# Softmax sums of an attention kernel taken on ScalarE from the score chunks, with a log-sum shift, and the last batch dispatched in two half steps

## The edit

- The score chunks get a second reader: after VectorE's maximum, ScalarE takes exp(score - max) of the chunk with its row sum (512 more activations of 128x512 with accumulation); the output itself is not used. The score bank is free only then. One Ln per quad of 16 chunks and a subtraction give `-max - ln(sum)`, which takes the place of `-max` in the two extra rows of the second product. So `p_t` comes out normalised.
- Gone: the products with ones, GpSimd's additions, Ln and Exp of the sums at 128x512, and VectorE's scaling of the head; gamma and the residual are applied in one VectorE operation from the bank.
- The factor 1/sqrt(dq) goes into the norm of the queries.
- Moved from ScalarE: `xn` (2 a batch), `xn4` (2), `k_hi` (2) to GpSimd, `n0` to `n3` (4) to VectorE; `k_lo` (2) from VectorE to GpSimd. `q_hi` is made by a norm straight from `x`, no longer copied.
- The dispatch of the last batch is cut into two steps of one half (128 rows) each, with 8 sends each; `rows` and `slot_i` have 3 buffers, not 2.
- All tables are new: `PREPARE` 64 to 68, `LEAD` 5 to 6, `WEIGHTED` 6.75 to 5.5, GpSimd's `send` from 63 to 42.75 (one every 2 slots; 38.25 for batch 14 and 31.75 for batch 15, one every slot).

```diff
-GPSIMD = {"rstd": 5.5, "res0": 9.25, "res1": 10.25, "lat_rstd": 25, "rstd2": 28.75, "rstd4": 38}
+GPSIMD = {"rstd": 2.5, "res0": 6.5, "res1": 8.25, "k_hi0": 17, "k_hi1": 20.5, "lat_rstd": 20.5, "rstd2": 27.5, "rstd4": 37.25, "xn0": 3, "xn1": 4.75, "xn40": 37.5, "xn41": 38, "k_lo0": 21.75, "k_lo1": 23.25}
-GPSIMD_OUT = {"rstd": 14.25, "send": 63}
+GPSIMD_OUT = {"rstd": 2, "send": 42.75}
+GPSIMD_NEXT = {"rstd": 4.5, "send": 38.25}
+GPSIMD_LAST = {"rstd": 18.5, "send": 31.75}
+SEND_STEPS = 2, 1, 1
-WEIGHTED = 6.75
-LEAD = 5
+WEIGHTED = 5.5
+LEAD = 6
...
+    for s in range(B + 1):
+        ks = halves_of(s, B)
+        origin = SLOTS * min(s + 1, B) - (SLOTS // HALF if ks == (0,) else 0)
+        n = max(0, min(2, s - B + 3))
+        table, step = dispatch[n], SEND_STEPS[n]
...
+            def score_chunk(n):
+                step, h = divmod(n, H4)
+                quad, c = divmod(step, C)
+                if c == 0 and h == 0 and quad >= 2:
+                    w.wait_ge(log_sum_ok, quad - 1)
+                w.wait_ge(score_max, n + 1)
+                e.activation(weights[n % 2][:, :], psum[2 + n % NSCORE][:, :], ACT.Exp, bias=max_col[quad % 2][:, h, c:c + 1],
+                             accum_out=sum_col[quad % 2][:, h, c:c + 1]).then_inc(free[2 + n % NSCORE], 1)
...
-                e.activation(p_t[step % 2][:, h, :], psum[n % 2][:, :], ACT.Exp, scale=SCALE).then_inc(free[n % 2], 1)
+                e.activation(p_t[step % 2][:, h, :], psum[n % 2][:, :], ACT.Exp).then_inc(free[n % 2], 1)
...
+                if what == "ln":
+                    for i in range(NSCORE):
+                        w.wait_ge(free[2 + i], scores_before(i, C * H4 * (quad + 1)))
...
+                    e.activation(log_col[quad % 2][:, :, :], sum_col[quad % 2][:, :, :], ACT.Ln).then_inc(log_sum_ok, 1)
...
-                    e.activation(sum_sb[:, :], bank[:, :], ACT.Ln).then_inc(done, 1)
...
-                    e.activation(sum_sb[:, :], sum_sb[:, :], ACT.Exp, scale=-1.0).then_inc(inv_ok, 1)
...
+                if what == "shift":
...
+                    e.tensor_tensor(shift[quad % 2][:, :, :], max_col[quad % 2][:, :, :], log_col[quad % 2][:, :, :],
+                                    ALU.subtract).then_inc(shift_ok, 1)
```

More of the change, by code:

```diff
@@ new lines @@
+GPSIMD_OUT = {"rstd": 2, "send": 42.75}
+SYNC_OUT = {"out": 15.75}
+VECTOR_TAIL = {"add": 2}
+TENSOR_MAX = {"max": 2.5}
+SCALAR_MAX = {"ln": 0.75, "max": 2.75}
+VECTOR_MAX = {"shift": 1, "max_lo": 4.5}
+SYNC_MAX = {"max": 7.75}
+SUMS = 0.75
+TENSOR_NEXT = {"x0": 10.75, "x1": 18, "route": 20.75, "place": 22.25}
+SCALAR_NEXT = {"x0": 10.5, "x1": 16.25, "exp": 19.5}
+VECTOR_NEXT = {"stats0": -0.25, "stats1": 3.25, "rows0": 6.5, "rows1": 14.25, "peak": 20.5, "top0": 20.5, "top1": 20.5, "top2": 22, "place0": 22, "place1": 22.25, "place2": 25}
@@ L104, in schedule @@
             out.append((n - AHEAD, 1, ("score", n)))
-        if "add" in core and n // H4 % C == 1:
-            out.append((n + 1, 2, ("add", n)))
+        if "total" in core:
+            out.append((n - AHEAD + SUMS, 1, ("score", n)))
         if "weighted" in core and n % H4 == 0:
@@ L113, in schedule @@
         out += [(SLOTS * b - PREPARE + o, 4, ("prep", b, what)) for what, o in prepare.items()]
-        for what, o in dispatch.items():
-            for n in range(HALF * dims["TOPK"] if what == "send" else 1):
-                out.append((SLOTS * (b + 1) + o + n, 5, ("disp", b, what, n)))
+    for s in range(B + 1):
[3 more added lines that the diff above has]
+        table, step = dispatch[n], SEND_STEPS[n]
+        for what, o in table.items():
+            if what[-1] in "01" and what[:-1] in ("x", "stats", "rows") and int(what[-1]) not in ks:
+                continue
+            if what == "out" and ks == (0,):
+                continue
+            for n in range(len(ks) * dims["TOPK"] if what == "send" else 1):
+                out.append((origin + o + n * step, 5, ("disp", s, what, n)))
     return [(at, ev) for at, _, ev in sorted(out, key=lambda x: x[:2])]
@@ L128, in bank_stage @@
         what = "b" + what[1]
-    elif ev[0] == "tail" and what[:4] == "sums":
-        what = "sums"
     elif ev[0] == "tail" and what == "max_lo":
         what = "max"
+    elif ev[0] == "tail" and what != "max":
+        return None
     elif ev[0] == "disp" and what in ("peak", "exp"):
@@ L180, in build @@
         if stage and stage not in use:
-            i = min((read_last[i], taken[i], i) for i in range(3))[2]
-            use[stage] = 5 + i, taken[i]
+            i = min((read_last[i], taken[i], i) for i in range(NSHARE))[2]
+            use[stage] = 8 - NSHARE + i, taken[i]
             taken[i] += 1
@@ L208, in build @@
         out_in = [sem(f"out_in{i}") for i in range(NX)]
-        sent = [sem(f"sent{i}") for i in range(2)]
+        sent = [sem(f"sent{i}") for i in range(NROW)]
         pool_ready = sem("pool_constants_ready")
@@ L282, in build @@
         ones = sb("ones", [P, P])
-        rows = [sb(f"row{i}", [P, HALF, ROW]) for i in range(2)]
-        slot_i = [sb(f"slot_i{i}", [P, HALF, TOPK], I32) for i in range(2)]
+        rows = [sb(f"row{i}", [P, HALF, ROW]) for i in range(NROW)]
+        slot_i = [sb(f"slot_i{i}", [P, HALF, TOPK], I32) for i in range(NROW)]
         def A(name, shape, dt=F32):
@@ L316, in build @@
         max_col = [A(f"max_col{i}", [P, H4, C]) for i in range(2)]
+        sum_col = [A(f"sum_col{i}", [P, H4, C]) for i in range(2)]
+        log_col = [A(f"log_col{i}", [P, H4, C]) for i in range(2)]
+        shift = [A(f"shift{i}", [P, H4, C]) for i in range(2)]
+        weights = [A(f"weights{i}", [P, T]) for i in range(2)]
         max_hi = A("max_hi", [H4 * C, P], F32R)
@@ L401, in build, with scores_before @@
         U = 2 * NEXP
-        full_a = [BC * B // 2] * 4 + [0] + taken
+        def scores_before(i, n):
+            return (n + NSCORE - 1 - i) // NSCORE
+        full_a = [BC * B // 2] * 2 + [scores_before(i, BC * B) for i in range(NSCORE)] + [0] + taken
         def sent_before(b):
-            return 16 * HALF * TOPK * (b // 2)
+            return 16 * HALF * TOPK * (b // NROW)
         def halves(t):
@@ L462, in stacks_free @@
                     w.wait_ge(full[1], n // 2)
[L463 to L464 removed]
+                    for i in range(NSCORE):
+                        w.wait_ge(full[2 + i], scores_before(i, n))
             load_x(0)
@@ L548, in _ @@
                 load_weights(e_)
-            for i in range(2):
-                w.wait_ge(sent[i], sent_before(B))
+            for i in range(NROW):
+                w.wait_ge(sent[i], sent_before(B + NROW - 1 - i))
             load_rows(0)
@@ L687, in score_chunk @@
                 b, head, c, h = place(n)
-                take(2 + n % 2, n // 2)
+                bank = 2 + n % NSCORE
+                take(bank, n // NSCORE)
                 if n % BC < HPH:
@@ L691, in score_chunk @@
                     w.wait_ge(k_in[b % 2][h], 16 * 3 * (b // 2 + 1))
-                e.matmul(psum[2 + n % 2][:, :], q_st[b % 2][0:SK, head, c * P:(c + 1) * P], k_st[b % 2][0:SK, head, :],
-                         start=True, stop=True).then_inc(full[2 + n % 2], 1)
+                e.matmul(psum[bank][:, :], q_st[b % 2][0:SK, head, c * P:(c + 1) * P], k_st[b % 2][0:SK, head, :],
+                         start=True, stop=True).then_inc(full[bank], 1)
             def key_chunk(n):
@@ L717, in finish_quad, with dispatch @@
             def finish_quad(quad, what):
[L718 to L739, removed]
+                bank, done = turn_of("tail", what, quad)
+                w.wait_ge(shift_ok, quad + 1)
+                cols = shift[quad % 2][:, :, :].rearrange("p h c -> p (h c)")
+                e.transpose(bank[0:H4 * C, 0:P], cols, ident[:, :]).then_inc(done, 1)
+            def dispatch(s, what, _):
+                b, ks = min(s, B - 1), halves_of(s, B)
                 if what in ("x0", "x1"):
@@ L742, in dispatch @@
                     w.wait_ge(rows_ok, 2 * b + k + 1)
-                    bank, done = turn_of("disp", what, b)
+                    bank, done = turn_of("disp", what, s)
                     for c in range(C):
-                        m = e.transpose(bank[:, c * P:(c + 1) * P], rows[b % 2][:, k, c * P:(c + 1) * P], ident[:, :])
+                        m = e.transpose(bank[:, c * P:(c + 1) * P], rows[b % NROW][:, k, c * P:(c + 1) * P], ident[:, :])
                     m.then_inc(done, 1)
                 elif what == "route":
-                    for k in range(HALF):
-                        bank, n = use["disp", f"x{k}", b]
+                    for k in ks:
+                        bank, n = use["disp", f"x{k}", s]
                         w.wait_ge(free[bank], n + 1)
-                    bank, done = turn_of("disp", what, b)
-                    for k in range(HALF):
+                    bank, done = turn_of("disp", what, s)
+                    for k in ks:
                         for c in range(C):
@@ L757, in dispatch @@
```

(90 more changed lines are left out.)

265 lines of the change are left out of this document (111 added, 154 removed), and 9 rows, old and new, of tables (SCALAR, TENSOR, VECTOR).

## What the kernel has to compute

```python
def _L1_xattn_ref(q, k, v, gamma):        # q: normed x, k = v = ctx_2048, per batch 256 x 512
    qh = q.reshape(B, h, dq, Lq)          # h = 8 heads, dq = 32, Lq = Lk = 512
    kh = k.reshape(B, h, dq, Lk)
    vh = v.reshape(B, h, dv, Lk)
    qk = jnp.einsum('bhdq,bhdl->bhql', qh, kh) / sqrt(dq)
    sm = jax.nn.softmax(qk, axis=-1)
    ret = jnp.einsum('bhql,bhdl->bhdq', sm, vh)
    return gamma * ret.reshape(B, Dv, Lq)
# then: x = x + that; rows normed, routed to 8 of 64 experts, gathered per expert (256 slots each),
# silu(gate) * up, down, weighted and added back.
```

## Baseline

| what | before |
|---|---|
| time, median of 3 (range) | 1679.66 us (1679.21 to 1683.04) |
| the profiled execution: its own time, its span | 1685.69 us, 1683.9 us |
| busy over the span: PE, DVE, ACT, POOL | 1511.5, 1282.8, 990.1, 790.1 us |
| 600 to 900 us: PE products for the sums, L735 and L728 | 20.2 us and 10.7 us |
| 600 to 900 us: ACT normalising `xn` (L864), both forms; `prob` (L901); `k_hi` (L940) | 16.2 + 8.1; 13.9; 4.9 us |
| 600 to 900 us: ACT Exp and Ln of the sums (L983, L979) | 6.0 and 5.3 us |
| 600 to 900 us: POOL adding `p_t` (L1498), DMA issues (L1510) | 48.5 and 79.8 us |

### Profiler output for the unedited kernel

How to read it: one execution, slowest core, us unless ns; L and a number is a source line. 1 busy time by engine, 2 the same in 40 slices (tenths; PEclk the granted TensorE clock), 3 DMA queues, 4 the chain that set the end, 5 groups by cost and what they waited for, 6 DMA issues and landing times.

```text
span 1683.9 us, 25739 instructions
## 1 busy us (share of the span) xinstructions
PE 1511.5 (90%) x8528; PEld 976.0 (58%) x8528; DVE 1282.8 (76%) x2866; ACT 990.1 (59%) x1874; POOL 790.1 (47%) x893
## 2 busy tenths in 40 slices
PE   5689999999999999999999989717999999999970
PEld 2444444544544544544544544216999999999960
DVE  2376678788788788788788777426999999999950
ACT  3336656656656656656656655404777677767740
POOL 5122233654645645645655645772444444444440
PEclk8789999999999999999999998858999999999995
DMA  9968782734734634623523422127999999999969
GB/s 316 312 207 287 244 277 77 226 120 132 218 121 138 211 108 128 183 91 111 156 84 89 121 61 60 36 88 247 317 300 311 313 301 317 306 303 316 299 93 196
DMA packets 156099, 329.25 MB, mean 196 GB/s; under 512 B 28010, under 2 KB 38122, under 8 KB 154944
## 3 DMA queue, kind: packets, MB, share of 16 engines
q1 hardware_dynamic: 115968, 247.80, 44.2%
q0 software_dynamic: 40000, 79.82, 22.0%
HBM read 149.64 MB, written 173.21 MB: 192 GB/s over the span
## 4 chain that ended last, share of the span: by engine, by line
PE 76%; DVE 7%; SPq 5%; issue 3%; POOL 3%; DMA 3%; ACT 1%; POOLq 0%; ACTq 0%; DVEq 0%
PE bank L701 8%; PE bank L692 6%; PE bank L713 6%; PE bank L810 6%; PE bank L812 5%; PE bank L811 5%; PE bank L670 5%; PE bank L735 4%; PE bank L796 3%; PE bank L615 3%; POOL slot_rows L1510 2%; SPq L493 2%; DVE max_col L1221 2%; PE bank L643 2%; SPq L446 2%
## 5 line engine op out<-in xcount | busy, mean ns | idle before, releaser
L1221 DVE TENSOR_REDUCE max_col<-bank 128x1 f32<-128x512 f32 x512 | 340.3, 682 | 153.7 <-PE bank L692 153.3
L967 ACT ACTIVATE p_t<-bank 128x512 f32<-128x512 f32 x512 | 294.6, 597 | 209.9 <-PE bank L701 205.6
L1510 POOL DMA_INDIRECT slot_rows<-row,slot_i x256 | 255.9, 1000 | 77.0 <-issue 76.8
L701 PE MATMUL bank<-q_stack,k_stack 98*128 98x512 f32 x512 | 276.5, 542 | 11.3 <-DMA q_stack<-max_lo 7.0
L1498 POOL TENSOR_TENSOR p_sum<-p_t 128x512 f32<-128x512 f32 x128 | 167.7, 1317 | 198.8 <-ACT p_t L967 197.1
L810 PE MATMUL bank<-x_slots_t_hi,gate_up_hi 128*128 128x256 f32 x768 | 227.7, 296 | 1.8 <-DVE x_slots_t_lo L1352 1.4
L812 PE MATMUL bank<-x_slots_t_lo,gate_up_hi 128*128 128x256 f32 x768 | 217.6, 283 | 0.0
L811 PE MATMUL bank<-x_slots_t_hi,gate_up_lo 128*128 128x256 f32 x768 | 217.2, 283 | 0.0
L692 PE MATMUL bank<-k_stack,q_stack 96*128 96x512 f32 x512 | 212.5, 416 | 3.8 <-DVE max_col L1221 3.5
L701 PEld LDWEIGHTS bank<-q_stack,k_stack 98*128 98x128 f32 x512 | 97.4, 191 | 199.3 <-issue 175.1
L1552 POOL DMA_INDIRECT out_rows<-y_slots,row_ids x64 | 101.7, 1589 | 155.0 <-ACT y_slots L1049 141.4
(11 more groups left out here) (187 smaller groups left out, 3079.5 us busy)
## 6 DMA issues: line engine op xcount, KB each, us to landing
gate_up<-in_gate_up SPq DMA_DIRECT2D x64, 768.0 KB, 8.0
slot_rows<-row SPq DMA_DIRECT2D x64, 577.0 KB, 9.0
x_slots<-slot_rows SPq DMA_DIRECT2D x64, 577.0 KB, 6.2
k_stack<-prob SPq DMA_DIRECT2D x192, 128.0 KB, 4.2
down<-in_down SPq DMA_DIRECT2D x64, 384.0 KB, 8.6
q_stack<-x_t SPq DMA_DIRECT2D x128, 128.0 KB, 2.4
out_rows_odd<-row SPq DMA_DIRECT2D x17, 512.0 KB, 5.8
x<-in_x SPq DMA_DIRECT2D x16, 512.0 KB, 3.6
```

The costliest lines, as they stand in the source:

```text
L701: e.matmul(psum[n % 2][:, :], k_st[b % 2][0:SKM, head, j * P:(j + 1) * P], q_st[b % 2][0:SKM, head, :], start=True, stop=True).then_inc(fu ...
L967: e.activation(p_t[step % 2][:, h, :], psum[n % 2][:, :], ACT.Exp, scale=SCALE).then_inc(free[n % 2], 1)
L1221: e.tensor_reduce(max_col[quad % 2][:, h, c:c + 1], psum[2 + n % 2][:, :], X, ALU.max, negate=True).then_inc(free[2 + n % 2], 1)
L1510: e.indirect_dma_start(out=slots_dram, in_=rows[b % 2][:, k, :], in_offset=None, out_offset=bass.IndirectOffsetOnAxis(ap=slot_i[b % 2][:, ...
```

## Measured

The edit cost 7.1% of the run time.

The kernel became slower: 1800.04 us (median of 9, 1795.35 to 1808.98) against 1682.4 us (median of 10), ratio 1.0709, 95% interval 1.0689 to 1.0729. The profiled execution of after has a span of 1793.4 us against 1683.9 us, 109.5 us more.

What follows compares the result with a forecast made beforehand. TensorE set the pace before; the limit was to pass to ScalarE at 60 to 61.5 us a batch. 1680 - 33 (end) + 12 (steady stage) + 3 (start) = 1662 us, range 1635 to 1698.

Steps and rivals of the forecast that it cites:

- GpSimd gains eight passes of a like size, which it has room for: Steady first stage: GpSimd loses 10.5 us of additions a batch and has room for eight moved passes of similar size.
- ScalarE comes to 58.5 to 60 us a batch and becomes the limit: Steady first stage: ScalarE, at about 40 us a batch, gains 28.1 us of activations, loses 9.4 us, and sets the period.
- The strongest way to end slower: Score banks: ScalarE's fixed order stalls the two-bank exchange, 3.5 us more a batch, giving 1700 us; slower overall had chance 0.22.
- TensorE loses 6.2 us a batch and could run at about 54: Steady first stage: dropping the products with ones frees TensorE 6.2 us a batch, allowing about 54 us.
- The period is 60 us: Steady first stage before the change: five batches of 60 us in 300 us, paced by TensorE.
- 33 us saved at the end: From last exponentials to expert stage: 78 us falls to 45 us through earlier sends and half the last batch dispatched under attention.
- The expert stage stays: Expert stage after the attention: claimed to keep its time, with no gain or loss.

## Looking back

### Why the prediction was wrong

The main cause of the outcome, shown by runs: eight passes a batch (four norms, two of `k_hi`, two of `k_lo`) of 128x512 were moved to GpSimd, where the four norms take 2.1 to 2.3 us instead of 0.81 us, and where `k_lo` collides with two VectorE passes on the path that leads to TensorE's next product. With these passes back on ScalarE and VectorE alone the kernel took 1738.4 us instead of 1800.0; with only `k_lo` back 1768.3, with only the four norms back 1759.9. Next to it stands the second reader of the score chunks on ScalarE, worth 27 us (1738.4 against 1711.2 us without it, 12 to 42 us between single executions), but only once those passes are back; leaving it out alone changed 1800.0 to 1797.1 us. Of the 118 us, 29 are still there in the kernel without both, and their cause is open. In that kernel a batch takes 65.9 us; TensorE is idle 22.6 of 300 us, and its granted clock is 0.94, where it was idle 2.7 us at a clock of 1.00. Among the parts of the change that were never put back are the four passes `n0` to `n3`, moved from ScalarE to VectorE, and the products with ones.

Point by point:

- "GpSimd gains eight passes of a like size, which it has room for." This step failed, and it decided the outcome. Room was there (153 of 300 us busy), but room is not the price of a pass on a chain. The norm of `x` stood right ahead of the phi product, which is TensorE's first product with the normed `x`; on GpSimd its two halves took 4.15 us and TensorE waited 2.1 us for them in every batch. The first batch came 8.5 us later for it, and with the norms back on ScalarE the 8.5 us were gone. The size was wrong too. The nearest rows of the kernel before were GpSimd's additions at 1.31 us and its residual at 1.29 us, and the `k_lo` subtraction did take 1.29 us, but a subtraction and multiplication by two values per partition took 2.08 us on GpSimd. VectorE takes 0.54 us for that same form on the rows to be sent.
- The collision was not in the prediction at all. VectorE's two scalings of the latent tile, both with two operands from SBUF, took 0.74 us before and 2.1 and 2.0 us (means) beside GpSimd's `k_lo`; with `k_lo` moved back to VectorE 0.74 us again. The Trainium skill, "SBUF — State Buffer", section "Who interferes with whom", says that a VectorE instruction with two SBUF inputs and a GpSimd instruction that reads SBUF contend for a shared port, an exclusive lock. The trace agrees in one pair, where 1.97 us is 0.74 and most of the subtraction's 1.28. It does not give the whole price: without the second reader the same scaling took 2.45 us, more than the 2.02 us of both together, and what adds the rest is open. Nor did the order of the recorded starts decide who waits: the scaling had begun 0.12 us before the subtraction in that pair, yet it was the scaling that was drawn out.
- "ScalarE comes to 58.5 to 60 us a batch and becomes the limit." The price of one activation was nearly right (0.683 and 0.196 us forecast, 0.704 and 0.219 measured), the sum was not: ScalarE was busy 223 of 300 us, 52 us of a batch's 69.5. The rows' durations of neighbouring instructions overlap in time, so they may not be added (the lines further down). And with the second reader left out ScalarE fell to 137 of 300 us without moving the distance of batches, so it was not the limit in this kernel.
- The strongest way to end slower that was named, the exchange of the score bank through product, maximum and exponential at 3.5 us more a batch, did not decide the outcome either: the kernel without the second reader took 1797.1 us. It was there behind the other cause. With the moved passes back TensorE waited 14.2 of 300 us for the second reader, 3.2 us a batch, and leaving that reader out then gained the 27 us; how much of it is the exchange and how much ScalarE's time was not told apart.
- "TensorE loses 6.2 us a batch and could run at about 54." It lost the products (20.2 and 10.7 us in 300), and no run showed a gain from it. By the distance of 63.0 us, TensorE's own work is an estimated 62.4 less 6.5, so 55.9 us. The forecast was that the period would stay at 60 to 61.5 us; in the changed kernel a batch takes 69.5 us, 13.6 more than TensorE's own work: 6.5 us idle (28 of 300 us), and the rest because what it does is slower. The key product went from 544 to 590 ns in the mean, the score product from 400 to 459 and the out_w product, the first behind the wait for the relu, from 618 to 1056. By the granted clock of 0.93 the clock is an estimated 4.9 us of 69.5. In the kernel with the passes back and without the second reader the same estimate gives 5.0 us idle and 4.0 us for the clock (0.94), of the 10.0 us by which its 65.9 us exceed 55.9. That the products with ones had filled TensorE where it would else have waited for others would explain why their loss returned nothing; it was only argued.
- "The period is 60 us." It was 63.0 us, read from one event a batch over fifteen batches. The 60 came from counting 20 records in a window of 300 us, in which a fifth batch was only partly inside.
- "33 us saved at the end." What follows the last exponential was forecast at 45 us and took 42.1 us from that exponential's start, so this term held. The base was wrong: the last exponential of before began at 1080.3 us, not 1069, since the chain of waits leaves out what is not on it, and 66.4 us, not 78, became 42.1. And the half step put ahead of the last exponentials had been given no price: the time from the last scaling to the last exponential grew by 27.9 us. Together, 168.6 us became 172.2, so nothing was saved. Of the 27.9 us, 4.0 are one wait of TensorE for the first half's rows, which came behind GpSimd's norm at 1201.8 us and the sends ahead of it. The granted clock of that piece was 0.77, against 0.93 before. The rest was not isolated.
- "The expert stage stays." 537.2 and 537.6 us: right.

### What to carry to other kernels

A pass moved to an engine with idle time is priced by its length on that engine, for its own form of operation, and by what waits behind it, not by the room on the engine; what runs on the partner engine in the same moment belongs to the price. When two suspects limit in parallel, leaving out one can show nothing: here one was worth 3 us alone and 27 us behind the other, so both orders are to be run before one is called harmless. Work taken from the busiest engine need not shorten the time: here 6.5 us a batch of TensorE's products went, and no run showed a gain. An interval between batches is read from marks of one event, never from the number of records in a window.

### What the runs showed of the hardware

Neighbouring ScalarE instructions overlap in the records. The timeline of the changed kernel in a dense stretch:

```profile
655.47 0.71 ACT L942 ACTIVATE weights<-bank,max_col 128x512 f32<-128x512 f32 x1
656.04 0.23 ACT L942 ACTIVATION_READ_ACCUMULATOR weights<-bank,max_col 128x1 f32 x1
656.13 0.63 ACT L952 ACTIVATE p_t<-bank 128x512 f32<-128x512 f32 x1
656.61 0.73 ACT L942 ACTIVATE weights<-bank,max_col 128x512 f32<-128x512 f32 x1
```

From one `weights` to the next are 1.14 us, while the three durations add up to 1.57 us. A pair of an accumulating and a plain exponential costs the engine 1.14 us. By that the second reader costs it less than the 0.92 us of its rows: two plain exponentials back to back took 1.08 us in the records with 0.60 us for one, so one takes about 0.49 us of the engine, and the second reader an estimated 0.65 us.

GpSimd's time for a pass of 128x512 depends on the operation more than on the number of tiles it reads: a copy with a cast (`k_hi`) took 0.63 us, additions and subtractions of two tiles 1.28 us, and the subtract-and-multiply with one tile and two values per partition 2.08 us. All 32 of the norms of `x` ahead of the phi product lie between 2.06 and 2.11 us, and so do those of the kernel without the second reader, so the time belongs to the form and not to a neighbour. The Trainium skill, "GPSIMD Engine Reference", section "4.1 Engine selection", calls work with one input roughly line-rate there; the copy bears this out and the norm does not, at 2.08 us against VectorE's 0.54.
